# Two states of 64 channels in a partition block instead of four of 32, copies made inside the on-chip memory, and GpSimd with every fourth product

## The edit

The partitions of sequences 1 to 3 hold two states of 64 channels. The copies are made from one part of the on-chip memory to the other, eight DMAs of 128 KB a block, without DRAM. B and C need eight rows each, spread in two parts; the buffers of the copies move. GpSimd makes 2 of 8 products, as in sequence 0, and TensorE sums pairs of units. Loads that use the same buffers move with them, and some waits change: the ReLU inputs of blocks 4 to 7 now lie in rows of `BB` and wait for the quantised MLP's integers, not for GpSimd's softplus corrections.

```diff
-GROUPS = 4
+GROUPS = 2
+STATES = NS // GROUPS
...
 def on_pool(q):
-    return q % 8 in ((3, 7) if q < UNITS else (2, 5, 7))
+    return q % 8 in (3, 7)
...
+REPLICATE_BEFORE = {3: 2}
...
-        drep = [BB[:, 8:12, :], BB[:, 4:8, :]]
-        durep = [CB[:, 8:12, :], CB[:, 4:8, :]]
+        drep = [BB[:, 4 + 2 * i:6 + 2 * i, :] for i in range(2)]
+        durep = [CB[:, 4 + 2 * i:6 + 2 * i, :] for i in range(2)]
...
-            return x2[:, (m + 3) % 4, :] if a == 0 else pairs[:, m % 4, :]
+            if a > 0:
+                return pairs[:, m, :] if m < 4 else BB[:, 8 + m, :]
+            return x2[:, (m + 3) % 4, :]
...
+        def state_row(g):
+            return g if g < 4 else g + 4
...
             def load_res(b):
-                    sp.wait_ge(S["da_ready"], UNITS * b + UNITS - NS)
+                    sp.wait_ge(S["dbu_ready"], PAIRS * (b + 1))
...
-            def spread_rows(b):
-                for half, (dst, landed) in enumerate(((Brep, b_in), (Crep, c_in))):
+            def spread_rows(b, part):
+                for half, (dst, landed) in enumerate(((BB, b_in), (CB, c_in))):
+                    if part == 1 and half == 0:
+                        sp.wait_ge(S["a_ready"], TT * b)
+                    elif part == 1:
+                        sp.wait_ge(S["q_ready"], 4 * TT * b)
...
             def replicate(b, j):
-                sp.wait_ge(S["delta_ready"], NBLK * b + j + 1)
-                sp.dma_start(rep_dram[j], delta[:, j, :]).then_inc(S["rep_out"], 16)
-                sp.wait_ge(S["du_ready"], NBLK * b + j + 1)
-                sp.dma_start(rep_dram[NBLK + j], du[:, j % 2, :]).then_inc(S["rep_out"], 16)
...
-                sp.wait_ge(S["rep_out"], 32 * (n + 1))
-                for src, dst, landed in ((rep_dram[NBLK + j], durep[j % 2], du_in), (rep_dram[j], drep[j % 2], delta_in)):
-                    for g in range(GROUPS):
-                        sp.dma_start(dst[g * ROWS:(g + 1) * ROWS, :, :],
-                                     src.rearrange("(q i) t -> i q t", q=GROUPS)).then_inc(landed, 16)
+                for src, dst, ready, landed in ((du[:, j % 2, :], durep[j % 2], "du_ready", du_in[j % 2]),
+                                                (delta[:, j, :], drep[j % 2], "delta_ready", delta_in[j % 2])):
+                    sp.wait_ge(S[ready], NBLK * b + j + 1)
+                    for q in range(GROUPS):
+                        for g in range(GROUPS):
+                            sp.dma_start(dst[g * ROWS:(g + 1) * ROWS, q, :], src[q * ROWS:(q + 1) * ROWS, :]
+                                         ).then_inc(landed, 16)
...
-                    if m >= 4:
-                        sc.wait_ge(S["sp_err_ready"], NBLK * a + m - 3)
+                    if m >= 4 and a == 0:
+                        sc.wait_ge(S["sp_err_ready"], m - 3)
+                    elif m >= 4:
+                        sc.wait_ge(S["q_ready"], 4 * TT * a)
...
-                def quad_sum(g):
+                def pair_sum(m):
...
-                    pe.wait_ge(S["prod_done"], dve_products(UNITS * b + 4 * g + 4))
-                    pe.wait_ge(S["pool_prod"], pool_products(UNITS * b + 4 * g + 4))
+                    pe.wait_ge(S["prod_done"], dve_products(UNITS * b + 2 * m + 2))
+                    pe.wait_ge(S["pool_prod"], pool_products(UNITS * b + 2 * m + 2))
```

More of the change, by code:

```diff
@@ L155, in nsum_at @@
     return 2 * m + (7 if m % (NS // 2) == 0 else 5)
[L158 to L164, removed]
 def replicas(b, j):
-    return 2 * 16 + 16 * GROUPS * (NBLK * (b - 1) + j)
+    return (32 if j % 2 == 0 else 0) + 16 * GROUPS * GROUPS * (NBLK // 2 * (b - 1) + j // 2 + 1)
 def spreads(b):
-    return 2 * 16 + 16 * GROUPS * b
-REPLICATE_BEFORE = {j: min(i for i in range(3, ROUTED + 3) if STAGE.visits[SHARED + i - 3] >= NS * (j - 1))
+    return 2 * 16 + 16 * GROUPS * 2 * b
+REPLICATE_BEFORE = {3: 2}
+REPLICATE_BEFORE |= {j: min(i for i in range(3, ROUTED + 3) if STAGE.visits[SHARED + i - 3] >= NS * (j - 1))
                     for j in range(4, NBLK)}
@@ L204, in build @@
         iota = sb("iota", [P, ROUTED + 1])
-        ones_row = sb("ones_row", [P, NE])
+        ones_row = ones[:, 0:NE]
         earlier = sb("earlier", [P, P])
@@ L253, in build @@
         prod = [pairs[:, i, :] for i in range(4)] + [late_pairs[:, i, :] for i in range(4)]
-        slots = [CB[:, 12 + i, :] for i in range(4)] + [BB[:, 12 + i, :] for i in range(4)] + prod
-        Brep = BB[:, 0:4, :]
-        Crep = CB[:, 0:4, :]
+        slots = [CB[:, 12 + i, :] for i in range(4)] + prod[0:4] + [BB[:, 12 + i, :] for i in range(4)] + prod[4:8]
         A_first = x3T[:, 2, 0:NBLK * NS].rearrange("p (j n) -> p j n", j=NBLK)
-        drep = [BB[:, 8:12, :], BB[:, 4:8, :]]
-        durep = [CB[:, 8:12, :], CB[:, 4:8, :]]
+        drep = [BB[:, 4 + 2 * i:6 + 2 * i, :] for i in range(2)]
+        durep = [CB[:, 4 + 2 * i:6 + 2 * i, :] for i in range(2)]
         guwT = BB[:, 0:4, :]
@@ L367, in build @@
             "a_shift_ready "
-            "du_ready dbu_ready da_ready scan_done prod_done rep_out pool_prod nsum_done y_done "
+            "du_ready dbu_ready da_ready scan_done prod_done pool_prod nsum_done y_done "
             "rows_ps rows_ready gu_done eth_ready t1_done t2_done down_done shared_done y_ready "
-            "mix_done out_done zeros xs_zeroed scattered ys_back route_ready rank_ps route_done "
+            "mix_done out_done xs_zeroed scattered ys_back route_ready rank_ps route_done "
             "gate_sums gate_ready weights_ready skip_ready row_shifted "
@@ L382, in build @@
         spread = [sem(f"spread{i}") for i in range(4)]
-        b_in, c_in, delta_in, du_in = spread
+        b_in, c_in = spread[0:2]
+        delta_in, du_in = [spread[2], sem("delta_in")], [spread[3], sem("du_in")]
         late_in = [sem(f"late_in{i}") for i in range(LATE_RING)]
@@ L453, in load_res @@
                 else:
-                    sp.wait_ge(S["da_ready"], UNITS * b + UNITS - NS)
+                    sp.wait_ge(S["dbu_ready"], PAIRS * (b + 1))
                 sp.dma_start(x1n, batch_x(b)).then_inc(S["x_res"], 16)
             def load_gate_up_T(b):
-                sp.wait_ge(S["dbu_ready"], PAIRS - 6 if b == 0 else PAIRS * (b + 1))
+                sp.wait_ge(S["dbu_ready"], PAIRS * b + PAIRS - (6 if b == 0 else 4))
                 sp.dma_start(guwT, gu_wT[b]).then_inc(S["guT_in"], 16)
             def load_gate_up(b):
-                used = UNITS - 12 if b == 0 else UNITS * (b + 1)
+                used = UNITS * b + UNITS - (12 if b == 0 else 8)
                 sp.wait_ge(S["prod_done"], dve_products(used))
@@ L474, in load_mlp_down @@
                 else:
-                    sp.wait_ge(S["dbu_ready"], PAIRS * b + PAIRS - NS // 2)
+                    sp.wait_ge(S["prod_done"], dve_products(UNITS * (b + 1)))
+                    sp.wait_ge(S["pool_prod"], pool_products(UNITS * (b + 1)))
                 sp.dma_start(dnwT, dn_wT[b]).then_inc(S["dn_in"], 16)
@@ L482, in bc_rows @@
                 sp.wait_ge(S["bc_out"], 16 * b + 16)
-            def spread_rows(b):
-                for half, (dst, landed) in enumerate(((Brep, b_in), (Crep, c_in))):
+            def spread_rows(b, part):
[4 more added lines that the diff above has]
+                        sp.wait_ge(S["q_ready"], 4 * TT * b)
                     for g in range(GROUPS):
-                        rows = bc_dram[half * NS + 4 * g:half * NS + 4 * g + 4, :]
-                        sp.dma_start(dst[g * ROWS:(g + 1) * ROWS, :, :],
+                        first = half * NS + STATES * g + 4 * part
+                        rows = bc_dram[first:first + 4, :]
+                        sp.dma_start(dst[g * ROWS:(g + 1) * ROWS, 8 * part:8 * part + 4, :],
                                      rows.rearrange("n t -> (n t)").partition_broadcast(ROWS)
@@ L493, in replicate @@
             def replicate(b, j):
-                n = NBLK * (b - 1) + j
-                sp.wait_ge(S["delta_ready"], NBLK * b + j + 1)
-                sp.dma_start(rep_dram[j], delta[:, j, :]).then_inc(S["rep_out"], 16)
-                sp.wait_ge(S["du_ready"], NBLK * b + j + 1)
-                sp.dma_start(rep_dram[NBLK + j], du[:, j % 2, :]).then_inc(S["rep_out"], 16)
[L500 to L503, removed]
+                if j < 2:
                     sp.wait_ge(S["lin_ps"], 2 * TT * b)
@@ L587, in load_experts @@
                 for j in range(ROUTED + 6):
-                    for i in range(4, NBLK):
+                    for i in range(3, NBLK):
                         if REPLICATE_BEFORE[i] == j:
@@ L602, in load_late_shared @@
             def load_late_shared():
-                sp.wait_ge(S["nsum_done"], sums(B, 0))
+                sp.wait_ge(S["nsum_done"], PAIRS * B)
                 for w in range(NSH):
@@ L654, in _ @@
                     wait(sp, "q_ready", 4 * TT * (b - 1) + 2 * TT)
-                    spread_rows(b)
+                    spread_rows(b, 0)
```

(70 more changed lines are left out.)

9 lines of the change are left out of this document (1 added, 8 removed).

## The program it belongs to

```python
    delta = softplus(einsum('dr,blr->bld', dt_proj_weight, dt) + dt_proj_bias)
    def step(h, inputs):                      # h: 1024 channels x 16 states
        d_t, B_t, C_t, u_t = inputs
        dA = jnp.exp(d_t[..., None] * A)
        h = h * dA + (d_t * u_t)[..., None] * B_t[:, None, :]
        y = jnp.einsum('bdn,bn->bd', h, C_t)
        return (h, y)
    _, ys = jax.lax.scan(step, h0, xs)        # 512 steps
    y = jnp.swapaxes(ys, 0, 1) + u * D
    y = y * silu(z)
...
x = x + mixer(_layernorm(x))
x = x + _L0_xattn_ref(_layernorm(x), fside_BxS2xS2_0, ctx_1024)
x = x + _L0_ffn_ref(_layernorm(x), gate_w, w1, w2, w3, ...)
```

## Baseline

| | before |
|---|---|
| time, median of 3 runs | 1900.18 us (1896.05 to 1903.17) |
| the profiled execution: its time, its span | 1902.7 us, 1900.9 us |
| busy share of PE, DVE, ACT, POOL | 72%, 68%, 42%, 56% |
| DMA: bytes, mean rate | 296.29 MB, 156 GB/s |
| chain that ended last, by engine | PE 39%, DMA 17%, DVE 11%, POOL 11%, issue 10%, SyncE queue 7% |
| stages with a scan, sequences 1, 2, 3 | about 451 to 765, 902 to 1217, 1355 to 1670 us |
| one scan on DVE, one input for two units on POOL | 1.22 us, 2.37 us |
| one product with C: on DVE, on POOL | 0.67 us, 1.27 us |
| loads of ew_up (512 KB) and of a replica (256 KB each, 192 in all), issue to landing | 5.2 us, 4.5 to 7.6 us |
| idle on PE before the experts' L2115, ended by the load of ew_up | 86.6 us |
| idle on PE before the rows' transposes L2091, ended by their load | 127.8 us |

### Profiler output for the unedited kernel

The page is one execution under the profiler, slowest core; times in us unless marked ns, Lnnn a source line. Parts: engine busy times, 40 slices in busy tenths (PEclk is TensorE's granted clock), DMA queues, the critical chain, the costliest instruction groups (busy, mean ns, idle before and its releaser), DMA issues.

```text
span 1900.9 us, 19978 instructions
## 1 busy us (share of the span) xinstructions
PE 1367.3 (72%) x5568; PEld 751.3 (40%) x5568; DVE 1292.7 (68%) x2121; ACT 794.2 (42%) x1375; POOL 1060.0 (56%) x684
## 2 busy tenths in 40 slices
PE   7578689982857668993667667998285766745995
PEld 4233234430524444341334434344052444323783
DVE  4689996766747877765857867886574877776212
ACT  3775442455224544346423444346531444313032
POOL 0499992037856976205967676603785777631101
PEclk9799899995877888997788878999587888877997
DMA  3440004135377886335157886513637788630694
GB/s 112 190 166 23 0 1 144 34 95 145 116 192 221 250 240 205 116 101 144 53 163 214 246 271 200 199 33 108 153 103 186 210 249 244 205 132 23 254 350 143
DMA packets 126476, 296.29 MB, mean 156 GB/s; under 512 B 14880, under 2 KB 15136, under 8 KB 123552
## 3 DMA queue, kind: packets, MB, share of 16 engines
q1 hardware_dynamic: 119088, 274.05, 47.4%
q0 software_dynamic: 5120, 16.78, 2.5%
q10 hardware_dynamic: 2160, 4.19, 0.6%
HBM read 239.40 MB, written 55.57 MB: 155 GB/s over the span
## 4 chain that ended last, share of the span: by engine, by line
PE 39%; DMA 17%; DVE 11%; POOL 11%; issue 10%; SPq 7%; ACT 4%; DVEq 0%; POOLq 0%; ACTq 0%
PE bank L2115 10%; DMA ew_up<-in_exp_w 7%; PE bank L1962 6%; PE bank L2245 4%; POOL work L772 4%; DMA rep_dram<-du 4%; SPq L513 3%; PE bank L2049 3%; DMA hm<-xs_dram 3%; PE bank L2144 3%; PE bank L2136 2%; DVE bank L1436 2%; PE bank L1975 2%; DMA wst<-in_w_in 2%; PE bank L2002 1%
## 5 line engine op out<-in xcount | busy, mean ns | idle before, releaser
L779 POOL TENSOR_TENSOR work<-BB,CB 128x1024 f32<-128x1024 f32 x192 | 453.7, 2369 | 89.7 <-DVE bank L1436 48.1
L1436 DVE TENSOR_TENSOR_SCAN bank<-bank,work 128x512 f32<-128x512 f32 x336 | 403.1, 1218 | 88.6 <-ACT bank L1072 87.4
L1072 ACT ACTIVATE bank<-BB,A_sb 128x512 f32<-128x512 f32 x384 | 261.2, 689 | 335.9 <-DVE CB L1443 108.3
L2115 PE MATMUL bank<-x3T,ew_up 128*128 128x128 f32 (+1 forms) x1488 | 278.3, 338 | 88.0 <-DMA ew_up<-in_exp_w 86.6
L2115 PEld LDWEIGHTS bank<-x3T,ew_up 128*128 128x128 f32 x1488 | 239.9, 215 | 186.6 <-DMA ew_up<-in_exp_w 104.6
L2091 PE MATMUL bank<-ident,hm 128*128 128x128 f32 x276 | 49.6, 309 | 139.9 <-DMA hm<-xs_dram 127.8
L772 POOL TENSOR_TENSOR work<-du,BB 128x1024 f32<-128x1024 f32 x63 | 147.2, 2356 | 4.4 <-DVE work L1711 4.4
L1458 DVE SCALAR_TENSOR_TENSOR etm<-etm,bank 128x128 f32<-128x128 f32 (+1 forms) x124 | 38.9, 314 | 158.7 <-ACT etm L1128 158.2
L1975 PE MATMUL bank<-xT,wst 128*128 128x512 f32 x256 | 119.9, 614 | 14.6 <-DVE ew_up L1406 7.8
L1072 ACT ACTIVATE bank<-delta,x3T 128x512 f32<-128x512 f32 x128 | 86.2, 688 | 104.2 <-DVE work L1443 53.6
L714 POOL TENSOR_TENSOR col<-col,halfpow 128x4 f32<-128x4 f32 (+1 forms) x8 | 7.8, 972 | 207.2 <-DVE col L1587 207.2
(11 more groups left out here) (273 smaller groups left out, 2771.2 us busy)
## 6 DMA issues: line engine op xcount, KB each, us to landing
ew_up<-in_exp_w SPq DMA_DIRECT2D x93, 512.0 KB, 5.2
CB<-rep_dram SPq DMA_DIRECT2D x96, 256.0 KB, 4.5
BB<-rep_dram SPq DMA_DIRECT2D x96, 256.0 KB, 7.6
ew_dn<-in_exp_w SPq DMA_DIRECT2D x93, 256.0 KB, 5.7
hm<-xs_dram SPq DMA_DIRECT2D x69, 256.0 KB, 5.2
ys_dram<-x3T SPq DMA_DIRECT2D x69, 256.0 KB, 5.4
wst<-in_w_in SPq DMA_DIRECT2D x64, 256.0 KB, 2.7
wst<-in_out_w SPq DMA_DIRECT2D x32, 256.0 KB, 3.0
```

The costliest lines, as they stand in the source:

```text
L779: nc.gpsimd.tensor_tensor(dBu[:, k % CHUNK_SLOTS, :, :], Brep[:, g:g + 1, :].broadcast_to([P, 2, T]), durep[j % 2][:, q0:q0 + 2, :], ALU.m ...
L1072: nc.scalar.activation(R[q % RING][:, :], src, ACT.Exp, scale=(A_first if b == 0 else A_sb)[:, j, n:n + 1]).then_inc(S["da_ready"], 1)
L1436: V.tensor_tensor_scan(slot(b, c) if on_pool(q) else R[q % RING][:, :], R[q % RING][:, :], dBu[:, c // 2 % CHUNK_SLOTS, c % 2, :], 0.0, AL ...
L2115: ins = mm(gu_bank(v)[:, part * n:(part + 1) * n], w[:, part * D + k * P:part * D + (k + 1) * P], rhs, start=(k == 0), stop=(k == KD - 1))
```

## Measured

New time over old: 0.9373, so faster.

| | before | changed |
|---|---|---|
| time, median of 4 runs | 1898.12 us (1892.48 to 1903.17) | 1778.74 us (1777.94 to 1780.45) |
| ratio, 95% interval | | 0.9373 [0.9344, 0.9402] |
| span of the profiled execution | 1900.9 us | 1776.5 us |

The account below looks back on a forecast made before the run. The prediction took transfers to bound the routed part of the scan stages, with copies sharing the experts' queue. 3 x (30 + 5 - 5 + 5 - 3), or 96 us, gave 1804, said as 1812 us, range 1765 to 1860.

Parts of the forecast that it names:

- the stages are stalls and not work: Scan stages of sequences 1 to 3: of 314 us, DVE busy 230 and POOL 231, neither bounds; some 84 us stalls.
- The bytes: Routed part of each scan stage: about five blocks' copies drop 7.5 MB; at 250 GB/s, 30 us gained a stage.
- The trip to DRAM: Block's start: 2.0 us of store ahead of 5.5 us of load goes; 5 us gained a stage on early blocks.
- The split of the products: Scan stages: 16 products move from POOL (20 us) to DVE (11 us), both still below stage length; 5 us charged.
- The start of a stage: Ahead of each stage: ReLU's wait for POOL goes, B and C rows arrive late; 5 us gained, 3 given back.
- the later residual and down weights: Ahead of each stage: residual and down weights load later and give back 3 us.
- The way to the other side: Copies slow as DRAM's, first scans 10 us late, DVE's 11 us in full: 1913 us; chance of slower 0.04.
- the 8 us that I then added for gains lost in the fixed orders: Whole kernel: fixed orders may keep some transfer time from becoming scan time, so 1812 us instead of 1804.

## Afterwards

### Why the prediction was right, and several of its terms were not

The kernel went from 1898 to 1779 us, inside the forecast range of 1765 to 1860 and 33 us below the forecast of 1812. The main cause is how the copies of delta and delta*u are made: with the trip through DRAM and the 2.5 MB a block put back, and all else as changed, the kernel took 1878.6 us, which is 100 of the 119 us. They cost in two ways at once, on the SyncE queue, where they hold up the experts' loads behind them, and on the DMA engines. The hold is the time from the first issue of a block's copies to the next load for an expert. With either cost put back, TensorE stood again for the experts' rows: 11 us in the changed kernel, 43 with the queue made to stand, 56 with 1.5 MB of idle traffic a block, 92 with trip and bytes, 128 in the kernel before.

The 100 us are rather too many than too few. That run held the queue for 10.97 us a block, the kernel before for 9.94, and moved 6 MB more in all. At the 1.1 us of time that a microsecond of hold cost in the run with the stand, the longer hold would be up to 20 us (an estimate).

- **That the stages are stalls and not work** was right. A stage fell from 327 to 291 us while DVE's busy time rose by 9 us (238.7 to 247.6). The 314 us that the forecast gave a stage were a window that left out 13 us at its ends.
- **The bytes, put at 30 us a stage** (7.5 MB of copies no longer moved among the routed visits, at 250 GB/s), were too large by a third. The same 1.5 MB a block as one idle store cost 60.3 us, or 20 a stage. The forecast turned every microsecond of transfer into one of time; it called the DMA engines 87 to 90% busy from two stretches of 25 us, and over the whole part with routed visits it is 82%. Perhaps some of the transfer hides behind the scan; that was not tried.
- **The trip to DRAM, put at 5 us a stage**, is the term that was mis-sized most. I priced it as lateness of the copies in the early blocks. It acts in every block, by its stand: the in-order queue waited some 4.5 us for the stores (27.1 us in six blocks of sequence 1), and the experts' weights and rows could not be issued. With the queue made to stand behind the copies and nothing else changed, the kernel took 1830.4 us, 17 us a stage more; with the trip put back, which brings 0.5 MB a block too, 1842.3 us, 21 a stage. Three nearly empty issues a block (32 KB each) alone cost 29.4 us. The forecast had the store's landing, 2.0 us at the stage's start, and read it by its length and not by what stood behind it on its queue.
- The Trainium skill, "DMA: Bandwidth & Descriptors", section "Issuing engines are not separate DMA queues", says that issuing from several engines saves only the sequencer's time, "which is usually small relative to the DMA itself". The trace agrees on one transfer: a copy took 0.6 us to issue and 3.4 to 4.1 us to land. But on the shared queue the issues add up ahead of loads that TensorE waits for, and three of 0.5 us a block cost 29.4 us. Whether a second issuing engine would save it was not tried.
- The Trainium skill, "Perfetto Trace Analysis", section "What "DMA-bound" means", counts the issuing sequencer among the limits when its track is solid DMA slices. Here the trace differs: SyncE issued for only 33% of the part with routed visits before, and its queue limited the kernel all the same, by its waits.
- **The split of the products, charged with 5 us a stage**, cost next to nothing: with 3 of 8 on GpSimd again the kernel took 1773.1 us, 5.6 us less and within the intervals.
- **The start of a stage, put at 2 us gained net**, gained 6.0, 6.6 and 9.0 us in the trace. The ReLU's wait for GpSimd's corrections, which went, is worth about 3 us of each; put back alone it made the kernel 1795.6 us, 16.8 us more, of which some 9 at the starts and the rest by no known cause. The loss of 3 us that I charged for the later residual and down weights doesn't show in the gaps.
- **The way to the other side** that the forecast feared (copies as slow as from DRAM, late first scans, DVE's 11 us counting in full) did not come: the copies landed in 3.4 to 4.1 us, the first scans came sooner, and the split cost no more than 5.6 us.
- The sum was 96 us against 119 measured, and the 8 us that I then added for gains lost in the fixed orders were not needed. A stage's bytes were 10 us too dear, the stand 12 too cheap, the split 3 and the starts 4 to 7 too pessimistic. That the forecast lay as near as it did is in part luck, as the first of these errors hid some of the others.

The 1878.6 us of trip and bytes and the 16.8 us of the ReLU's wait make 1895.4 us by addition (not run together), against 1898.1 of the kernel before. This is no proof that nothing else counts: the first run put back more hold and bytes than were taken away, and 8 of the 16.8 us have no known cause. What the new layout, the moved loads and the split cost or gave together is open.

### What to carry to other kernels

A transfer on a shared in-order queue has two prices, its bytes and the time it keeps the queue from issuing what stands behind it; read the second from the starts of the issues around it, and count a wait on the queue, not only the length of the DMA. In this kernel, where a late load stops an engine whose order is fixed, a microsecond of hold came back as 1.1 us of time, for a stand and for small issues alike. The two prices overlap: the stand alone cost 52 us and the bytes alone 60, but trip and bytes together 100, and 31 us of hold added where the bytes were back already cost only 6. To tell the two apart, add a transfer that nothing waits for, and in another run a wait that moves nothing.

### What the runs showed of the hardware

- The eight copies of a block from one part of the on-chip memory to another took 0.61 us each to issue (2.42 us for four of 128 KB), the loads from DRAM before 0.44 us (1.74 us for four of 256 KB). The source is not the reason by itself: with the trip put back into the changed kernel, where a load fills 64 partitions and not 32, two loads of 256 KB from DRAM took 1.24 us, or 0.62 each.

```profile
522.20 1.24 SPq L515 DMA_DIRECT2D CB<-rep_dram  x2
```

- The copies of 128 KB landed in 3.4 to 4.1 us (median), against 4.5 to 7.6 for the 256 KB from DRAM before, and 3.9 to 4.9 with the trip put back, where a block has four such loads and not eight.
- The sums of the states cost TensorE nearly twice as much: eight matmuls into 32 columns each took 1.06 us together, eight into 64 columns 1.94 us, and their busy time in sequence 1 rose from 38.4 to 70.7 us. I had not counted this. The Trainium skill, "TensorEngine Tiling (Array Packing)", section "When to Use Tiling", gives four-fold packing for 32 columns and two-fold for 64, and the trace agrees (1.94 / 1.06 = 1.8). What it cost in time was not tried. Before, then after:

```profile
516.18 1.06 PE L2049 MATMUL bank<-CB,fold 128*32 128x512 f32 x8
```

```profile
514.15 1.94 PE L2046 MATMUL bank<-CB,fold 128*64 128x512 f32 x8
```

- TensorE's granted clock over the stage was 0.82 of 2.4 GHz before, with the engine busy for 69% of it (226.9 of 326.8 us), and 0.92 after, with the engine busy for 85% (246.9 of 290.8 us); both are means between its levels of 1.2 and 2.4 GHz. What the clock gave is not told apart here.
